# Router, routing chain, shared expert and first attention batch of a macaron layer rearranged

**Trace summary.** The page is one execution under the profiler, slowest core; times in us unless marked ns, Lnnn a source line. Parts: engine busy times, 40 slices in busy tenths (PEclk is TensorE's granted clock), DMA queues, the critical chain, the costliest instruction groups (busy, mean ns, idle before and its releaser), DMA issues.

```text
span 620.8 us, 9910 instructions
## 1 busy us (share of the span) xinstructions
PE 473.3 (76%) x3054; PEld 427.4 (69%) x3054; DVE 352.8 (57%) x982; ACT 266.3 (43%) x707; POOL 266.2 (43%) x277
## 2 busy tenths in 40 slices
PE   2994339999962599899989988999876589998000
PEld 2983329999851388789879987999765479997000
DVE  4159966666515356648755865543728746665243
ACT  5423316666610254444444443456441147776000
POOL 4315766555232163246325532322303076661675
PEclk9996659999985599999989999999977879999555
DMA  9410424666631010002001100003010035666455
GB/s 317 159 51 25 150 89 138 184 190 189 135 110 50 17 52 1 2 17 61 26 2 34 52 18 1 2 34 103 1 35 1 1 118 183 184 172 137 112 158 145
DMA packets 37809, 53.62 MB, mean 86 GB/s; under 512 B 5568, under 2 KB 30528, under 8 KB 37760
## 3 DMA queue, kind: packets, MB, share of 16 engines
q1 hardware_dynamic: 29760, 32.25, 15.3%
q0 software_dynamic: 7584, 20.72, 13.8%
q10 hardware_dynamic: 416, 0.02, 0.0%
HBM read 34.37 MB, written 18.61 MB: 85 GB/s over the span
## 4 chain that ended last, share of the span: by engine, by line
PE 62%; DVE 15%; DMA 9%; issue 6%; ACT 4%; POOL 4%; SPq 0%; ACTq 0%; POOLq 0%; DVEq 0%
PE bank L290 51%; PE bank L296 4%; DMA raw<-xn_dram,gather_at 4%; DMA stage<-y_dram,slot_i 3%; POOL stage L1393 2%; PE bank L443 2%; PE bank L483 1%; DVE x_sb L1146 1%; PE bank L342 1%; DVE pick_lane L1064 1%; DVE softmax_row L1269 1%; DVE v_sp L967 1%; DVE x_sb L981 1%; DVE ends L1032 1%; DVE v_sp L1279 1%
## 5 line engine op out<-in xcount | busy, mean ns | idle before, releaser
L1425 POOL DMA_INDIRECT raw<-xn_dram,gather_at x94 | 89.5, 953 | 73.0 <-PE bank L296 46.1
L1468 POOL TENSOR_TENSOR e_sp<-raw,e_sp 128x512 fp32r<-128x512 f32 x48 | 62.7, 1306 | 131.6 <-ACT e_sp L868 131.4
L290 PE MATMUL bank<-w_hi,xT 128*128 x376 | 93.2, 310 | 0.2 <-issue 0.2
L1393 POOL DMA_INDIRECT stage<-y_dram,slot_i x64 | 61.7, 964 | 57.8 <-DMA y_dram<-stage 28.9
L290 PEld LDWEIGHTS bank<-v_sp,e_sp 128*128 128x128 f32 x576 | 75.5, 193 | 3.2 <-POOL e_sp L1468 0.2
L290 PE MATMUL bank<-v_sp,e_sp 128*128 128x256 f32 x576 | 77.7, 285 | 0.0
L290 PE MATMUL bank<-g_sp,xT 128*128 128x512 f32 x288 | 75.5, 398 | 1.4 <-DVE g_sp L1172 1.4
L290 PEld LDWEIGHTS bank<-w_hi,xT 128*128 128x128 f32 x376 | 66.9, 196 | 1.2 <-issue 0.9
L290 PEld LDWEIGHTS bank<-g_sp,xT 128*128 128x128 f32 x288 | 52.0, 190 | 11.3 <-DVE g_sp L1172 2.1
L860 ACT ACTIVATE raw<-bank,softmax_row 128x512 f32<-128x512 f32 x48 | 33.2, 692 | 56.4 <-DVE softmax_row L1269 56.3
L290 PE MATMUL bank<-w_lo,xT 128*128 x188 | 54.3, 289 | 0.0
(11 more groups left out here) (158 smaller groups left out, 983.1 us busy)
## 6 DMA issues: line engine op xcount, KB each, us to landing
y_dram<-stage SPq DMA_DIRECT2D x94, 128.0 KB
xn_dram<-xn_all SPq DMA_DIRECT2D x5, 512.0 KB, 3.3
stage<-in_w_pack SPq DMA_DIRECT2D x6, 384.0 KB, 5.0
raw<-in_w_pack SPq DMA_DIRECT2D x6, 384.0 KB, 3.8
x_sb<-in_x SPq DMA_DIRECT2D x4, 512.0 KB, 5.4
out<-x_sb SPq DMA_DIRECT2D x16, 128.0 KB, 2.3
stage_more<-in_w_pack SPq DMA_DIRECT2D x5, 384.0 KB, 4.4
xn_dram<-raw SPq DMA_DIRECT2D x12, 128.0 KB, 1.7
```

The costliest lines, as they stand in the source:

```text
L290: m = pe.matmul(dst, lhs[k][l], rhs[k][r], start=(first and k == 0 and i == 0), stop=(last and k == n - 1 and i == 2), skip_group_check=True)
L1393: pool.indirect_dma_start(pair_buf[:, n % PAIRS, :], None, y_dram, bass.IndirectOffsetOnAxis(ap=slot_i[:, k, t:t + 1].bitcast(U32), axis=0 ...
L1425: pool.indirect_dma_start(row_buf[:, n % ROWS, :], None, xn_dram, bass.IndirectOffsetOnAxis(ap=gather_at[:, n:n + 1], axis=0)).then_inc(s_ ...
L1468: pool.tensor_tensor(e_sp[:, i, 1, :], e32[:, i, :], e_sp[:, i, 0, :].bitcast(F32), ALU.subtract).then_inc(s_e_lo, 1)
```

**Old kernel.**

| | us |
|---|---|
| time, median of 3 runs (lowest to highest) | 627.04 (626.67 to 631.45) |
| profiled execution, own time | 621.98 |
| profiled execution, span | 620.8 |
| TensorE busy (share of the span) | 473.3 (76%) |
| VectorE busy | 352.8 (57%) |
| ScalarE busy | 266.3 (43%) |
| GpSimd busy | 266.2 (43%) |

**Computes.**

```python
router_logits = x @ gate_w                                  # x: 2048 x 256, gate_w: 256 x 16
scores = sigmoid(router_logits)
_, selected = top_k(scores + expert_bias[None, :], 2)
top_scores = take_along_axis(scores, selected, axis=1)
top_scores = top_scores / (top_scores.sum(-1, keepdims=True) + 1e-20)
shared = silu(x @ shared_gate_w) * (x @ shared_up_w) @ shared_down_w
comb = zeros((T, E)).at[arange(T)[:, None], selected].add(top_scores)
for e in range(E):
    g, u = split(x @ experts_gate_up[e], 2)
    routed += comb[:, e:e + 1] * (silu(g) * u @ experts_down[e])
...
x = x + 0.5 * ffn(layernorm(x))
x = x + attention(layernorm(x))       # 3 heads of width 256, 4 batches of 512 tokens, softmax
x = x + 0.5 * ffn(layernorm(x))
```

**Patch.**

- The router multiplies with the gate as the stationary operand: one product of 16 x 512 for each batch in place of four of 128 x 16; the sigmoid is taken on that, and 16 x 128 pieces are turned back.
- The choice of experts is split after 12 of 16 tiles in FFN 1 too; routing (counts, prefix sum, slots, lanes, tiles) is rewritten in fewer steps, with float rounding in place of integer shifts and one scan in place of four shifted adds; in FFN 1 many of its operands lie in PSUM. GpSimd no longer makes lanes; VectorE splits 3 weight packs in place of 5, and loads and splits are reordered.
- The shared expert runs two blocks ahead of the tiles in FFN 1 (three before), and in FFN 2 all four behind them, interleaved with combine.
- The first attention batch is combined, normalised and turned by itself, in pieces of 256 tokens; the folds of the attention weights have two input buffers.

```diff
-    EARLY_SHARED = 3
+    EARLY_SHARED = 2
+    SPLIT_AT = 12
+    DVE_SPLITS = (1, 5, 9)
...
             def front_router(r, b):
+                x = front_x[r][b]
+                pe.wait_ge(s_pair_lo, r * FRONT_PAIRS + (b + 1) * BATCH_PAIRS)
...
+                three_pass(logits_t(r, b), [[gate_sp[:, part, k, :] for part in range(2)] for k in range(KH)],
+                           [[x[:, part, k, :] for part in range(2)] for k in range(KH)]).then_inc(s_logit, 1)
+
+            def turn_scores(r, b):
...
+                for t in range(b * TB, (b + 1) * TB):
+                    m = pe.transpose(logits_all[:, t * E:(t + 1) * E], score_t[n % 2][:, t % TB * P:(t % TB + 1) * P],
+                                     ident[0:E, 0:E])
...
             def shared_gu(r, b):
...
+                if r == 1 or b >= EARLY_SHARED:
+                    pe.wait_ge(s_hT_lo, (r + 1) * NI)
+                    pe.wait_ge(s_y_copy, (r + 1) * NI)
+                    pe.wait_ge(s_act, (r + 1) * NI)
...
+            def slots(r):
                 nonlocal routed
+                dve.wait_ge(s_rank, 2 * r + 2)
+                chained(dve.tensor_scalar(rounded[:, 1:], rank[:, NT, :], (P - 1) / 2.0, ROUND, ALU.add, ALU.add))
+                chained(dve.tensor_tensor_scan(ends[:], unrounds[r], rounded[:], 0.0, ALU.add, ALU.add))
                 chained(dve.tensor_tensor(where, rank[:, 0:NT, :], starts.unsqueeze(1).to_broadcast([P, NT, E]),
                                           ALU.add))
+                chained(dve.tensor_tensor(work, picks[r], where.unsqueeze(1).to_broadcast([P, TOPK, NT, E]), ALU.mult))
                 chained(dve.tensor_reduce(slot[:], work, AX, ALU.add))
+                chained(dve.tensor_scalar(tiles[r], slot[:], (1 - P) / 2.0, ROUND, ALU.add, ALU.add))
+                chained(dve.scalar_tensor_tensor(out=lane[:], in0=tiles[r], scalar=ROUND, in1=slot[:],
+                                                 op0=ALU.subtract, op1=ALU.subtract))
...
+            def pick_lanes(r, n0, n1):
+                for n in range(n0, n1):
+                    t, k = pairs_of[n]
+                    dve.tensor_scalar(pick_lane[:, n, :], lane_nos[r], lane[:, k, t:t + 1], token_no[:, t:t + 1],
+                                      ALU.is_equal, ALU.mult).then_inc(s_lane, 1)
...
+            def first_front():                       # VectorE
+                for t in range(TB):
+                    combine(0, t)
+                    dve.wait_ge(s_comb, (t + 1) * TOPK)
+                    norm_stats(1, t)
+                norm_scale(1, 0)
+                fold_split(len(folds) - 1)
+                dve.wait_ge(s_rstd[1], 1)
+                dve.wait_ge(s_xt, NI)
+                for t in range(TB):
+                    norm_rows(first_xn[:, t, :], t).then_inc(s_first_xn, 1)
+                for n in range(BATCH_PAIRS):
+                    at = slice(n * PAIR, (n + 1) * PAIR)
+                    dve.wait_ge(s_first_hi, n + 1)
+                    dve.tensor_tensor(xT[:, 0, 1, :, at], bank[n][:].rearrange("p (k n) -> p k n", k=KH),
+                                      xT[:, 0, 0, :, at].bitcast(F32), ALU.subtract).then_inc(s_first_lo, 1)
...
@@ TensorE, ahead of FFN 1 @@
-            shared_gu(0, 0)
-            shared_gu(0, 1)
-            rank_tokens(0)
-            shared_y(0, 0)
-            shared_gu(0, 2)
-            pack_experts(0)
-            shared_y(0, 1)
-            index_tokens(0)
-            shared_y(0, 2)
+            rank_tokens(0, False)
+            turn_scores(0, B - 1)
+            rank_tokens(0, True)
+            shared_gu(0, 0)
+            pack_experts(0)
+            index_tokens(0)
+            shared_y(0, 0)
+            shared_gu(0, 1)
+            shared_y(0, 1)
...
@@ TensorE, behind FFN 1 @@
+            shared_gu(0, 2)
             shared_gu(0, 3)
             fold(next(folded))
+            shared_y(0, 2)
+            fold(next(folded))
             shared_y(0, 3)
-            for n in folded:
-                fold(n)
-            attn_side = [attn_front(b) for b in range(B)]
-            run(attn_side[0])
+            fold(next(folded))
+            first_front()
...
@@ TensorE, FFN 2 @@
-            shared_gu(1, 0)
-            shared_gu(1, 1)
             for n in range(FRONT_PAIRS - BATCH_PAIRS, FRONT_PAIRS):
                 front_turn(1, n)
-            for n in range(FRONT_PAIRS - BATCH_PAIRS, FRONT_PAIRS):
-                front_router(1, n)
-            rank_tokens(1)
-            shared_y(1, 0)
-            shared_gu(1, 2)
+            front_router(1, B - 1)
+            rank_tokens(1, False)
+            turn_scores(1, B - 1)
+            rank_tokens(1, True)
             pack_experts(1)
-            shared_y(1, 1)
-            shared_gu(1, 3)
             index_tokens(1)
-            shared_y(1, 2)
-            shared_y(1, 3)
 
             ffn(1, lambda s: None)
+
+            shared_gu(1, 0)
+            for b in range(B):
+                if b + 1 < B:
+                    shared_gu(1, b + 1)
+                shared_y(1, b)
...
@@ VectorE, behind FFN 2 @@
             ffn(1, lambda s: None)
-            run(tail2())
+            shared_mul(1, 0)
+            for b in range(B):
+                if b + 1 < B:
+                    shared_mul(1, b + 1)
+                shared_lo(1, b)
+                shared_sink(1, b)
+                for t in range(b * TB, (b + 1) * TB):
+                    combine(1, t)
```

More of the change, by code:

```diff
@@ L95, in splits_by @@
     def splits_by(n, on_dve):
[L96 to L100, removed]
+        on = sum(i in DVE_SPLITS for i in range(n + 1))
+        return on if on_dve else n + 1 - on
     x_rows = x_in.rearrange("b (t p) h -> (b t) p h", p=P)
@@ L127, in macaron @@
             pass
+        with nc.sbuf_tensor("late_pad", [P, 2048], F32), nc.sbuf_tensor("xt_late", [P, 3, 2, KH, P], F32R) as xt_late:
+            pass
         a_sp = sbuf("a_sp", [P, 2, HEADS, KH, H], F32R)
@@ L131, in macaron @@
         g_sp = sbuf("g_sp", [P, 2, KH, N], F32R)
-        with nc.sbuf_tensor("stage_more", [P, 2 * WCOLS], F32) as stage_more:
+        with nc.sbuf_tensor("stage_more", [P, 2048], F32) as stage_more:
             pass
@@ L164, in macaron @@
         slot_i = sbuf("slot_i", [P, TOPK, NT], I32)
[L165 to L171, removed]
+        lane = sbuf("lane", [P, TOPK, NT], F32)
+        tile_sb = sbuf("tile_sb", [P, TOPK, NT], F32)
+        rounded = sbuf("rounded", [P, E + 1], F32)
+        unround = sbuf("unround", [P, E + 1], F32)
+        ends = sbuf("ends", [P, E + 1], F32)
+        tile_le = sbuf("tile_le", [P, E], F32)
         gather_at = sbuf("gather_at", [P, SLOT_TILES + 1], U32)
@@ L210, in macaron, with logits_t, shared_banks @@
         score, biased, where = tiles_by_expert(0), tiles_by_expert(1), tiles_by_expert(6)
-        picks, work = tiles_by_expert(2, TOPK), tiles_by_expert(4, TOPK)
+        work = tiles_by_expert(4, TOPK)
+        consts = bank[3]
+        picks = [bank[2][:].rearrange("p (k t e) -> p k t e", k=TOPK, t=NT), tiles_by_expert(2, TOPK)]
+        expert_nos, lane_nos, unrounds = ([consts[:, 0:E], expert_no[:]], [consts[:, E:E + P], lane_no16[:]],
+                                          [consts[:, E + P:2 * E + P + 1], unround[:]])
+        tiles = [consts[:, 192:192 + TOPK * NT].rearrange("p (k t) -> p k t", k=TOPK), tile_sb[:]]
+        tile_les = [consts[:, 256:256 + E], tile_le[:]]
+        counted = [consts[:, 280:281], tile_expert]
+        second = tiles_by_expert(2)
+        starts, end = ends[:, 0:E], ends[:, 1:E + 1]
+        def logits_t(r, b):
+            return bank[4 + b % 2 if r == 0 else 2][0:E, :]
         def o_tile(q):
             return bank[O_BANKS[q // 2]][:, (q % 2) * H:(q % 2 + 1) * H]
-        def shared_banks(b):
-            return (2, 3) if b % 2 == 0 else (4, 5)
+        def shared_banks(r, b):
+            return (2, 3) if b % 2 == 0 and (r, b) != (0, 0) else (4, 5)
         s_zeroed, s_const, s_small, s_fcb = sem("s_zeroed"), sem("s_const"), sem("s_small"), sem("s_fcb")
@@ L344, in front_turn, with front_router @@
                 m.then_inc(s_pair_t, 1)
[L346 to L349, removed]
+            def front_router(r, b):
+                x = front_x[r][b]
+                pe.wait_ge(s_pair_lo, r * FRONT_PAIRS + (b + 1) * BATCH_PAIRS)
+                if r == 0 and b == 0:
                     pe.wait_ge(s_gate_lo, 1)
[L351 to L359, removed]
+                if r == 0 and b >= 2:
+                    pe.wait_ge(s_sigmoid, b - 1)
+                if r == 1:
+                    pe.wait_ge(s_g_lo, 2 * B * HEADS)
+                three_pass(logits_t(r, b), [[gate_sp[:, part, k, :] for part in range(2)] for k in range(KH)],
+                           [[x[:, part, k, :] for part in range(2)] for k in range(KH)]).then_inc(s_logit, 1)
+            def turn_scores(r, b):
+                n = b if r == 0 else B
+                pe.wait_ge(s_sigmoid, n + 1)
+                if b == B - 1:
```

(267 more changed lines are left out.)

305 lines of the change are left out of this document (139 added, 166 removed).

**Forecast.** It took the kernel as bound around both routings by a TensorE and VectorE chain with shared blocks in the way, and behind FFN 2 by GpSimd's gathers. Terms -24 - 19 + 2 + 11 = -30 us, from 627 to 597 us, range 582 to 611.

**After the run.** New time over old: 0.9595, so faster.

| | before | after |
|---|---|---|
| time, median (lowest to highest), us | 628.52 (626.67 to 631.45, 4 runs) | 603.15 (602.57 to 604.47, 4 runs) |
| ratio, 95% interval | | 0.9595 (0.9549 to 0.9641) |
| profiled execution, time / span, us | 621.98 / 620.8 | 602.57 / 601.3 |

The change makes the kernel faster by 4.05% (3.6% to 4.5%), 25.4 us of the medians. The profiled execution before was 6.5 us faster than its own median, so the two profiles differ by only 19.5 us. The last experiment shows where those microseconds lie.

A forecast was written before the change was run, and what follows sets the result against it.

The forecast's parts named there:

- FFN 1, up to the first expert product: Head of FFN 1: without two shared blocks and slow routing steps, first gather near 61 us, not 85.55; minus 24 us.
- from FFN 1's last product to the first attention scores: Before attention: one more shared block, mostly given back by wide pieces and the second fold buffer; plus 2 us.
- FFN 2, from the last attention sum to the first gather: Head of FFN 2: without the four shared blocks the gather goes from 495.80 to near 477 us; minus 19 us.
- tail behind FFN 2's last product: Tail: shared blocks do not hide fully, and it grows from 47 to about 58 us; plus 11 us.
- The first sink: Tail: some 14 us after the tiles, from two blocks of about 6 us and a product of 2.94 us.
- The 13.07 us of 48 products ahead of the ranking: FFN 1: taken as two shared blocks on the chain ahead of the ranking, 13.07 us, which the change takes away.
- The feared way to lose: Tail clock at 0.5, over 20 us a batch (plus 40), weight splits holding FFN 1 at 80 us: about 640; slower, chance 0.03.

The follow-up runs named there:

- The last experiment: The kernel before, unchanged, profiled a second time: one execution of 634.9 us, span 633.7 us.

**Why the forecast of 597 us came out near 603 us.**

The main cause of the gain, 628.5 to 603.2 us: at the heads of both FFNs the slot tiles no longer wait for as much of the shared expert, nor for a VectorE chain slowed by GpSimd. With FFN 2's four shared blocks put back ahead of the tiles the kernel took 611.6 us, 8.4 us more; with the routing operands of FFN 1 put back into SBUF it took 609.5 us, 6.4 us more. The rest, some 10 us, was not taken apart by a run of its own: one block less ahead of the tiles in FFN 1, the narrow router and fewer routing steps in both.

Point by point, what was forecast and what the traces show (outside the two slot-tile loops, whose time differs from one execution to another):

| term | forecast, us | measured, us |
|---|---|---|
| FFN 1, up to the first expert product | -24 | -14.3 (92.17 to 77.87) |
| from FFN 1's last product to the first attention scores | +2 | -1.2 (43.9 to 42.7) |
| FFN 2, from the last attention sum to the first gather | -19 | -19.6 (49.9 to 30.3) |
| tail behind FFN 2's last product | +11 | +6.0 (47.1 to 53.0) |
| sum | -30 | -29.1 |

- FFN 1 is the step that failed. The forecast took the first gather for the start of the tiles. The gather itself came as forecast (61.63 us, forecast near 61), in part by luck: the lanes ahead of it were done at 58.3 us and not near 54, and the last weight split, which held it, ended at 60.7 us and not near 58. But TensorE's program still has a shared block and a half ahead of the tiles, and the routing weights stand between that block's steps on VectorE, so the first expert product came 16.2 us behind the gather, not 6.6. With the second shared block of FFN 1 cut to next to nothing the first product came at 70.03 us in place of 77.87, and the kernel took 595.2 us.
- FFN 2's head came out in size, and its mechanism held for most of it. The forecast put all 19 us down to the four shared blocks. With them put back the stretch from attention sum to gather was 45.6 us in place of 30.3, so they are 15.3 of the 19.6 us; 4.3 us belong to the narrow router and the shorter routing, which no run separated.
- The tail was right in its mechanism, wrong in size. Sinks (the steps that add a shared block's result to the tokens) and combines alternate near 11 us a batch, as forecast (10.5, 12.1 and 11.6 us from sink to sink). The first sink was forecast 14 us behind the tiles, but its first half was done after 9.6 us (548.29 to 557.87). The forecast took a row of 24 products of about 6 us for the gate and up products of one block. It is those of two: they have 12 products a block, and both blocks together took 5.74 us here. The 13.07 us of 48 products ahead of the ranking (counting the tokens of each expert) were misread too: the forecast counted them all as shared blocks, but the first 24 belong to the old router:

```profile
33.65 5.27 PE L290 MATMUL bank<-gate_sp,g_sp 128*128 128x16 f32 x24
```

- Before attention the forecast had a small loss, and it was a small gain. One more block is there, but it added less than the 10 us of TensorE forecast: TensorE's busy time between FFN 1's last product and the first attention scores rose from 21.92 to 27.29 us. What else was changed there gave back a little more than the block cost. No run separated the two.
- The feared way to lose did not come to pass: the granted clock in the tail was 0.71 on average, 0.57 and 0.50 around the later 12-product rows. Such a row took 1.70 us at full clock (556.16 to 557.86 us, clock 1.00) and 2.94 us at half of it, short against a batch of 10.5 us. And the weight splits ended at 60.7 us, not at 80.
- The errors offset each other: 9.7 us too much expected at the head of FFN 1, 5.0 and 3.2 us too little in the tail and before attention. The sum is close by luck. In the medians 25.4 us remain of the 29.1; the slot-tile loops, which took 153.3 us in one profile of the kernel before, 165.6 in another and 163.3 in the changed kernel, can account for such a difference.

The Trainium skill, page "SBUF — State Buffer", section "SBUF: two separate sides", says that VectorE and GpSimd share a pair of SBUF ports under an exclusive lock, and that a VectorE operation takes it in a 2-port mode or, against a GpSimd operation that reads SBUF, with two SBUF inputs. The trace agrees: eight lane operations from SBUF took 7.97 us beside GpSimd's splits and 1.86 us without them, and with PSUM as the source 2.64 and 2.63 us. In which mode the lane operations ran, no row shows.

**What to carry to other kernels.**

A stage begins when the last engine in order is free for it, not when its first transfer goes out: read what stands in TensorE's program between the gather and the first product before booking the gain. Work that fills an idle tail costs there what its first result delays plus what the alternation adds (6.0 us for the four shared blocks here), to be set against what it cost in the path (15.3 us). Short VectorE steps that run beside GpSimd's long ones are worth reading from PSUM, even where they are slower alone (2.63 us against 1.86 us for eight).

**What the runs showed of the hardware that was not expected.**

At every fourth tile TensorE's program loads the weight addresses of the next four into registers. In the first profile of the kernel before, the loop of FFN 2 showed 2.3 us of TensorE's weight loads waiting for nothing that the profile shows; in a second execution of the same program it was 7.9 us, and the loop took 81.1 us in place of 73.1. Six of these waits stand 6.4 to 6.5 us apart there, about the time of four tiles. GpSimd's gathers, too, waited 10.0 us in place of 4.0 for nothing that the profile shows. The profile does not count register loads, so that they are what differs is inferred from where the waits stand, and why one execution hides them is open; no run here tested it. It is a warning against one profile: between the two first profiles the kernel gained 29.5 us outside the slot-tile loops and lost 10.0 in them, which leaves the 19.5 us that the spans differ by. Two executions of the kernel before differ by 12.3 us in these loops, so one profile of each kernel cannot tell what part of the 10.0 us is the change's.
